# Four changes of order in a recommendation tower: the last softmax, the last store of a half, the gelu splits and the first transfers

**Profile.** How to read it: one execution, slowest core, us unless ns; L and a number is a source line. 1 busy time by engine, 2 the same in 40 slices (tenths; PEclk the granted TensorE clock), 3 DMA queues, 4 the chain that set the end, 5 groups by cost and what they waited for, 6 DMA issues and landing times.

```text
span 3110.2 us, 35646 instructions
## 1 busy us (share of the span) xinstructions
PE 3026.7 (97%) x13096; PEld 2294.0 (74%) x13096; DVE 1250.4 (40%) x1692; ACT 1050.9 (34%) x1304; POOL 1029.9 (33%) x518
## 2 busy tenths in 40 slices
PE   8999999999899999999999999979999999999998
PEld 6878888788787788878878888868888744444443
DVE  3140001400013100141058888863232259999922
ACT  1232111322123211233167887833434222222222
POOL 3434444364343444436421212143333501011010
PEclk9999999999999999999999999989999999999999
DMA  4323333253223333325320101122222411111310
GB/s 171 101 96 117 118 109 105 98 168 123 96 98 105 112 120 109 103 97 166 125 75 28 54 27 34 54 78 85 78 84 79 158 41 48 41 54 41 112 61 0
DMA packets 142149, 277.64 MB, mean 89 GB/s; under 512 B 10721, under 2 KB 82657, under 8 KB 141154
## 3 DMA queue, kind: packets, MB, share of 16 engines
q1 hardware_dynamic: 101042, 246.73, 24.3%
q10 hardware_dynamic: 39984, 29.52, 2.9%
q0 software_dynamic: 1024, 0.07, 0.0%
HBM read 235.38 MB, written 40.90 MB: 89 GB/s over the span
## 4 chain that ended last, share of the span: by engine, by line
PE 71%; issue 17%; POOL 9%; DVE 2%; ACT 0%; POOLq 0%; ACTq 0%; DVEq 0%
PE ps L296 16%; PE ps L297 16%; PE ps L298 16%; PE ps L1574 14%; POOL w_lo L855 8%; PE ps L1623 4%; PE ps L1514 2%; PE ps L1665 1%; PE ps L1638 1%; DVE u_t L1111 1%; POOL x_lo L855 1%; PE ps L1677 0%; DVE hT_hi L969 0%; DVE hT_lo L971 0%; PE ps L1383 0%
## 5 line engine op out<-in xcount | busy, mean ns | idle before, releaser
L855 POOL TENSOR_TENSOR w_lo<-raw,w_hi 128x1024 fp32r<-128x1024 f32 x272 | 653.7, 2403 | 869.2 <-ACT w_hi L492 755.9
L492 ACT ACTIVATE w_hi<-raw 128x1024 fp32r<-128x1024 f32 x224 | 237.5, 1061 | 938.8 <-PE ps L298 938.6
L296 PE MATMUL ps<-w_hi,x_lo 128*128 128x512 f32 x1024 | 400.9, 391 | 25.4 <-POOL w_lo L855 23.2
L296 PE MATMUL ps<-hT_hi,w_lo 128*128 128x512 f32 x1024 | 405.9, 396 | 17.4 <-DVE hT_lo L971 12.7
L297 PE MATMUL ps<-hT_lo,w_hi 128*128 128x512 f32 x1024 | 400.7, 391 | 0.0
L298 PE MATMUL ps<-hT_hi,w_hi 128*128 128x512 f32 x1024 | 400.6, 391 | 0.0
L298 PE MATMUL ps<-w_hi,x_hi 128*128 128x512 f32 x1024 | 400.1, 391 | 0.0
L297 PE MATMUL ps<-w_lo,x_hi 128*128 128x512 f32 x1024 | 400.1, 391 | 0.0
L992 DVE TENSOR_TENSOR h<-ps,b1row 128x512 f32<-128x512 f32 x64 | 39.7, 683 | 640.3 <-PE ps L298 640.3
L1027 DVE TENSOR_SCALAR stage<-ps,colt 128x512 f32<-128x512 f32 x64 | 48.1, 751 | 614.7 <-PE ps L298 614.7
L296 PEld LDWEIGHTS ps<-w_hi,x_lo 128*128 128x128 f32 x1024 | 193.4, 189 | 66.7 <-POOL w_lo L855 23.6
(11 more groups left out here) (163 smaller groups left out, 4892.4 us busy)
## 6 DMA issues: line engine op xcount, KB each, us to landing
raw<-in_w_units SPq DMA_DIRECT2D x272, 512.0 KB, 3.5
raw<-s_T SPq DMA_DIRECT2D x64, 512.0 KB, 4.5
s_T<-stage ACTq DMA_DIRECT2D x64, 256.0 KB, 2.3
at_T<-out_st SPq DMA_DIRECT2D x64, 256.0 KB, 2.3
at_t<-at_T SPq DMA_DIRECT2D x32, 512.0 KB, 3.3
raw<-in_x_units SPq DMA_DIRECT2D x24, 512.0 KB, 3.5
h<-in_x_units ACTq DMA_DIRECT2D x8, 512.0 KB, 10.3
b1row<-in_b ACTq DMA_DIRECT2D x16, 256.0 KB, 3.4
```

The lines of the kernel that those rows point to most:

```text
L296: pe.matmul(out, ll, rh, start=start, stop=False)
L492: act.activation(w_hi[u_slot(u, static)][:, :], raw[static % RAW][:, :], ACT.Identity).then_inc(hi_done, 1)
L855: pool.tensor_tensor(lo, raw[slot][:, :].rearrange("p (k b) -> p k b", k=2) if len(lo.shape) == 3 else raw[slot][:, :], hi.bitcast(F32), A ...
```

**Old kernel.**

- median of 3 runs: 3110.44 us (3109.31 to 3110.68)
- profiled execution, its own time: 3112.94 us
- span of its records: 3110.2 us
- mean granted TensorE clock: 0.991 of full
- PE (TensorE matmul) busy: 3026.7 us, 97%
- VectorE, ScalarE, GpSimd busy: 40%, 34%, 33%
- chain that ended last, by engine: PE 71%, issue 17%, POOL 9%, DVE 2%

**Task.**

```python
x = r_x                                  # (1024, 2048) float32, batch of 1024
def enc(W1, b1, g, be, W2, b2):          # two of these: er and ei; 2048 -> 2048 -> 4*512
    h = gelu(ln(x @ W1.T + b1, g, be))
    return (h @ W2.T + b2).reshape(1024, 4, 512)
sr, si = enc(er...), enc(ei...)
# complex attention over the 4 tokens, 8 heads of 64
ar = einsum('bhnd,bhmd->bhnm', qr, kr) + einsum(..., qi, ki)
ai = einsum(..., qi, kr) - einsum(..., qr, ki)
w  = softmax(sqrt(ar**2 + ai**2 + 1e-8) * 64**-0.5)
out_r, out_i = einsum('bhnm,bhmd->bhnd', w, vr), einsum(..., w, vi)
attn_r, attn_i = out_r @ Wo_r.T + bo_r, out_i @ Wo_i.T + bo_i
# per-token complex 512x512 matrices, pairwise cosines of phases times strength (embeddings),
# normalisation, a complex measurement, a dense layer with layer norm and gelu -> z
h = relu(concatenate([z, r_x], 1) @ W_top1 + b_top1)
y = relu(h @ W_top2 + b_top2) @ W_top3
```

**Change tried.** Four things are reordered. (1) VectorE and ScalarE run the softmax of the last batch tile (tile 7) after the value tile 0 instead of ahead of it, and GpSimd's wait for it moves from tile 1 to tile 7; TensorE's order stays. (2) ScalarE's last store of `s_T` in a half is issued in the next pass, behind its second weight unit, as it was already between the two encoders; TensorE's wait for the last evacuations becomes one per bank, and the loop over the halves is unrolled. (3) VectorE splits gelu chunks 0 to 3 ahead of the first top evacuation instead of 0 and 1, ScalarE does that first evacuation itself and later rounds the second weight unit after gelu 3 instead of after gelu 1; the other top evacuations and stores move back. (4) ScalarE issues two of the eight first x transfers; SyncE issues two weight units, waits for the first, and then issues the other x transfers with weight units between them; TensorE runs three matmuls on zeros and ScalarE one activation at the start.

```diff
...
-            with sp.Fori(0, HALVES) as half:
+            for u in range(2):
+                load(U_X + u, w_units[0, u], u)
+            sp.wait_ge(raw_in[0], U_X // RAW * 16 + 16)
+            for u in range(2, U_X):
+                sp.dma_start(x_raw[:, 2 * u:2 * u + 2, :], x_units[0, u].rearrange("p (k b) -> p k b", k=2)).then_inc(x_in[u], 16)
+                if u in (3, 5):
+                    load(U_X + u // 2 + 1, w_units[0, u // 2 + 1], u // 2 + 1)
+
+            for half in range(HALVES):
                 for e in range(2):
                     fixed = X_FROM
-                    with sp.Fori(0, fixed // RAW) as g:
+                    with sp.Fori(0 if half + e else 1, fixed // RAW) as g:
                         for s in range(RAW):
...
-            for u in range(U_X):
+            for u in range(2):
                 act.dma_start(x_raw[:, 2 * u:2 * u + 2, :], x_units[0, u].rearrange("p (k b) -> p k b", k=2)).then_inc(x_in[u], 16)
+            act.wait_ge(warm, 1)
+            act.activation(gel[1][:, 0:P], gel[0][:, 0:P], ACT.Identity)
             act.dma_start(colt[:, :], cols).then_inc(consts_in, 16)
...
-            with act.Fori(0, HALVES) as half:
+            for half in range(HALVES):
                 for e in range(2):
...
-                    def store_s(oc, n, kd, en=e):
-
-                        act.wait_ge(s_evac, half * (2 * OC) + en * OC + oc + 2)
-                        dst = s_T[en, bass.ds(half * BT, BT), :, kd, n, :].rearrange("t p b -> p t b")
+                    def store_s(oc, n, kd, en=e, hf=half):
+
+                        act.wait_ge(s_evac, hf * (2 * OC) + en * OC + oc + 2)
+                        dst = s_T[en, hf * BT:hf * BT + BT, :, kd, n, :].rearrange("t p b -> p t b")
                         act.dma_start(dst, stage[kd % 2][:, :].rearrange("p (t b) -> p t b", t=BT)).then_inc(st_out[kd % 2], 16)
...
-                                    store_s(OC - 1, N - 1, KD - 1, 0)
+                                    store_s(OC - 1, N - 1, KD - 1, 1 - e, half if e else half - 1)
                                 if j == 2:
...
-                    if e == 0:
+                    if e == 0 and half == 0:
                         with act.Fori(0, HC // 2) as hp:
...
                     def store_top(c):
-                        act.wait_ge(top_evac, it(4) + c + 1)
-                        act.dma_start(top_part[e, c, :, bass.ds(half * HB, HB)], stage[c % 2][:, :]).then_inc(st_out[c % 2], 16)
+                        act.wait_ge(top_evac, it(3) + c)
+                        act.dma_start(top_part[e, c, :, half * HB:half * HB + HB], stage[c % 2][:, :]).then_inc(st_out[c % 2], 16)
...
                                        scale=col(e * C_ENC + C_G + k), bias=col(e * C_ENC + C_BE + k)).then_inc(gelu_done, 1)
-                        if k == 1:
+                        if k == 3:
+
+                            act.wait_ge(w_used, it(U_PASS) + CREDIT_W + U_ENC1 + U_TOP)
+                            act.wait_ge(st_out[0], it(160) + 16)
+                            act.activation(stage[0][:, :], ps[:, 0, :], ACT.Identity).then_inc(top_first, 1)
                             high(half, e, u2 + 1, u2 + 1)
-                        if k in (2, 4, 6, 8):
-                            store_top(k // 2 - 1)
+                        if k == 4:
+                            act.wait_ge(top_first, it(1) + 1)
+                            act.dma_start(top_part[e, 0, :, half * HB:half * HB + HB], stage[0][:, :]).then_inc(st_out[0], 16)
+                        if k == 6:
+                            store_top(1)
                         if k == 11:
...
                     high(half, e, u2 + 3, u2 + 3)
+                    store_top(2)
+                    store_top(3)
...
                                 store_s(og * 4 + q - 1, og, q - 1)
-                    if e == 1:
+                    if e == 1 and half == HALVES - 1:
                         store_s(OC - 1, N - 1, KD - 1)
...
-            for u in range(4):
-                high_vo(u)
-            act.wait_ge(soft, T * SOFT_STEPS - SOFT_STEPS + 2)
-            act.activation(mag[:, :, :], square[:, :, 0, :], ACT.Sqrt).then_inc(mag_done, 1)
-            act.wait_ge(soft, T * SOFT_STEPS - SOFT_STEPS + 4)
-            act.activation(mag[:, :, :], mag[:, :, :], ACT.Exp, scale=HD ** -0.5).then_inc(exp_done, 1)
-            for u in range(4, U_X):
+            for u in range(U_X):
                 high_vo(u)
...
             value_tile(0)
+            act.wait_ge(soft, T * SOFT_STEPS - SOFT_STEPS + 2)
+            act.activation(mag[:, :, :], square[:, :, 0, :], ACT.Sqrt).then_inc(mag_done, 1)
+            act.wait_ge(soft, T * SOFT_STEPS - SOFT_STEPS + 4)
+            act.activation(mag[:, :, :], mag[:, :, :], ACT.Exp, scale=HD ** -0.5).then_inc(exp_done, 1)
             with act.Fori(1, T - 1) as t:
...
             wide(3, 0, 3)
-            pool.wait_ge(u_moved, 32)
-            with pool.Fori(1, T) as t:
+            with pool.Fori(1, T - 1) as t:
                 low_sv(t)
...
                     wide(t * 4 + sub, t, sub)
+            low_sv(T - 1)
+            pool.wait_ge(u_moved, 32)
+            for sub in range(SUB):
+                wide((T - 1) * 4 + sub, T - 1, sub)
...
+            dve.memset(gel[0][:, :], 0.0).then_inc(warm, 1)
             dve.sem_inc(h_evac, CREDIT_H)
...
-                    split_hidden(dve, it, 0)
-                    split_hidden(dve, it, 1)
+                    for k in range(4):
+                        split_hidden(dve, it, k)
                     dve.wait_ge(w_used, it(U_PASS) + CREDIT_W + U_ENC1 + U_TOP)
-                    for c in range(4):
+                    for c in range(1, 4):
...
                         if c == 1:
-                            for k in range(2, 6):
+                            for k in range(4, KH):
                                 split_hidden(dve, it, k)
-                    for k in range(6, KH):
-                        split_hidden(dve, it, k)
...
             turn_probs(slice(0, T - 1))
-            softmax_a(7, 1)
-            softmax_b(7)
-            softmax_c(7)
-            dve.wait_ge(soft, T * SOFT_STEPS)
-            turn_probs(slice(T - 1, T))
...
             value_tile(0)
+
+            softmax_a(7, 1)
+            softmax_b(7)
+            softmax_c(7)
+            dve.wait_ge(soft, T * SOFT_STEPS)
+            turn_probs(slice(T - 1, T))
             with dve.Fori(1, T) as t:
...
             pe.sem_inc(w_used, CREDIT_W)
-            with pe.Fori(0, HALVES) as half:
+            pe.wait_ge(warm, 1)
+            for i in range(3):
+                pe.matmul(ps[:, 7, :], gel[0][:, 0:P], gel[0][:, :], start=True, stop=True)
+            for half in range(HALVES):
                 for e in range(2):
...
                         for par in range(2):
-                            if par == 0:
-
-                                pe.wait_ge(s_evac, it(OC) + 1)
-
                             pe.wait_ge(h_evac, it(4 * HC) + hp * 8 + par * 4 + 4)
...
                                     for bt in range(BT):
+                                        if par == 0 and k == 0 and half + e:
+
+                                            pe.wait_ge(s_evac, it(OC) + 1 - BT + bt + 1)
                                         b = slice(bt * P, bt * P + P)
...
                     for oc in range(8):
-                        if oc < 4:
-                            pe.wait_ge(top_evac, it(4) + oc + 1)
+                        if oc == 0:
+                            pe.wait_ge(top_first, it(1) + 1)
+                        elif oc < 4:
+                            pe.wait_ge(top_evac, it(3) + oc)
                         else:
```

More of the change, by code:

```diff
@@ L188, in build @@
         y_row = pp_flat[0:1, KD * HB:KD * HB + B]
+        warm = sem("warm")
         consts_in = sem("consts_in")
@@ L209, in build @@
         top_evac = sem("top_evac")
+        top_first = sem("top_first")
         s_evac = sem("s_evac")
```

**Effect.** Faster: a run takes 1.7% less time than it did.

The kernel after took 3058.26 us (median of 4 runs, 3057.63 to 3059.40) beside 3110.56 us for the kernel before: ratio 0.983, 95% interval 0.9818 to 0.9842. The change is worth 52.3 us. The profiled execution of before took 3112.94 us, 2.4 us above that median, so the two traces lie a little further apart than the medians.

The account below looks back on a forecast made before the run. TensorE, busy for 97% of the span, was taken as the bound, with 83.5 us idle and low-clock stretches to win. Terms 12 + 11 + 9 + 6 = 38 us, from 3110.4 to about 3072 us, range 3060 to 3087.

Parts of the forecast that it names:

- Softmax of the last tile: Before the first v_t: moving tile 7's softmax and turning behind value tile 0 gains 12 us net of an 18.3 us wait.
- the size of what is moved: VectorE's softmax and turning of tile 7, taken as running from 2037.70 to 2052.62, 14.9 us.
- the new wait: Before tile 1's first attend: roots and exponentials following ScalarE's last evacuation cost an estimated 5 us.
- clock recovery included: At the softmax move: the net 12 us was said to contain TensorE's clock recovery, with no separate size.
- Boundary of the halves: Between the halves: deferring the store gains 9.5 us of wait on w_lo and 1.5 us of clock, 11 together.
- Gelu: Gelu stretches: twelve waits on hT_lo cost 12.7 us; two more splits in hand cover most, gaining 9 us.
- Start: Kernel start: staggering and early activation bring the first product about 4.5 us forward, warming about 1.5 us more: 6 us.
- the 1.5 us for warming products: Kernel start: warming products turn matmuls of 0.63 us into ones of 0.39, gaining about 1.5 us.

**Why the forecast had the direction right and the gain too small.**

The main cause of the measured outcome, 52.3 us, is that TensorE's idle time fell from 83.5 to 36.9 us and that most of the low clock behind its waits went too. Of the 53.4 us between the two profiles about 9 us are matmuls that no longer run at 1.2 GHz: 2.0 behind the boundary of the halves, 2.6 behind three gelu stretches, 1.0 at the first scores, 1.7 at the start of the value stage, 1.7 in the final layers, 0.2 at the start. The forecast said 38 us, from four terms. Each went like this.

**Softmax of the last tile, moved behind value tile 0: said 12 us, is 17.5 us in the traces and 18.5 us when it alone is put back in the kernel after.** Two steps failed. The first is the size of what is moved. The forecast took it as 14.9 us, up to the end of a copy at 2052.62 us, and read that end from the chain, a view which prints only its longest pieces:

```profile
2048.05 2.27 DVE u_t L1111
2050.35 2.27 DVE u_t L1111
2055.27 1.30 DVE v_t L1128 x2
```

Twelve more copies, of 0.2 us each, fill the hole before `v_t`. The moved work ran from 2037.70 to 2055.24, 17.5 us, so 2.6 us were lost in the reading. The second step, and the larger miss, is the new wait, put at 5 us between tiles 0 and 1 and found to be 0.6. The forecast gave no working for the 5. Behind value tile 0 GpSimd was idle during the copies, and all sixteen took 3.47 us:

```profile
2053.25 3.47 DVE L1132 COPY u_t<-probs 32x32 f32<-32x32 f32 x16
```

ScalarE's last evacuation of the tile began at 2046.70 us and the first v_t of the next tile at 2056.74, so the whole softmax tail took 10 us, and TensorE had work for all but 0.6 us of it. At their old 11.88 us the copies would have made that some 9 us (an estimate: 0.6 and the 8.4 us of the difference). That GpSimd was the cause was shown in the kernel before: with GpSimd held back by one added wait the copies took 3.47 us in place of 11.88, TensorE waited 9.9 us for v_t in place of 18.3, and the kernel took 3100.0 us in place of 3110.7. The Trainium skill, page SBUF — State Buffer, section Who interferes with whom, says that VectorE and GpSimd share a pair of ports as an exclusive lock, and that copies can take it; the traces agree as far as a copy of 0.2 us that lasted 2.3 us, as long as one of GpSimd's subtractions. The third part is the clock. The forecast called its 12 us net, "clock recovery included", but gave the clock no size, and its terms do not show how they make 12: the wait of 18.3 less 5 is 13.3, the moved 14.9 less 5 is 9.9. What the traces show is 18.3 less 1.5 and 0.6 of waits that are left, and 1.7 of clock, which is 17.9 and close to the 17.5 that were gained. The first sixteen products of attention took 3.72 us behind the long wait in before and 2.02 us in after:

```profile
2005.81 2.02 PE ps L1540 x16
```

**Boundary of the halves (the last store of a half deferred): said 11 us, is 11.9 us at the boundary itself, and 18.1 us when done alone in the kernel before.** The wait (9.8 us, said 9.5) and its clock (2.0 us, said 1.5) were priced well. What the forecast left out are the two other waits of the same part, 2.3 us, on the last evacuations of a pass, which became one per bank, and about 1 us in small even pieces, which may be the unrolled loops; that was not tried apart. These make about 15 us. What the 18.1 has above them lies, as far as the two profiles show, in code that the edit does not touch: two gelu stretches fewer had a fallen clock (1.8 us), and the final layers ran 1.7 us shorter.

**Gelu (two more splits ahead of the first top evacuation): said 9 us, is 11.8 us named in the traces and 14.9 us when it alone is put back in the kernel after.** The forecast looked for its 9 us in the waits on hT_lo; these gave 7.8, and 1.4 us came from the wait on the first top evacuation, which it did not name. That the two make 9.2 is in part luck. The step that failed is taking the waits as the whole cost. Behind them the clock had fallen in three passes, 0.8 to 0.9 us each and 2.6 in all, which the view of waits does not show, and some 2 us more lie between matmuls of these stretches where no wait is named. With matmuls on zeros in the same waits of the kernel before, and no wait taken away, the clock stayed at 1.00 in all four passes, the four gelu stretches were 2.6 us shorter in the trace, and the kernel was 3.1 us faster (3107.6 against 3110.7 us, interval of the ratio 0.998 to 0.9999). How often the clock falls there is not fixed: in three gelu stretches of four in before, in one of four in each of the three other kernels that kept the waits, in none of four where they were short or filled, with one trace of each kernel. What decides it in a given pass stays open. The Trainium skill, page TensorE: Matmul & The Clock Gate, section What's actually happening, says that the default state is throttled and that activity releases it; the granted clock in these traces goes between 0.50 and 1.00 in this way.

**Start (first transfers staggered, table load early, warming products): said 6 us, is 4.0 us, in the traces and when put back alone.** The first weight unit came to ScalarE at 6.02 us in place of 8.51 and the table load was done by then, but the first product began at 9.56 us, 3.8 us earlier, where 4.5 were said. The step that failed is the 1.5 us for warming products. They did raise the clock, for their own last starts were 0.42 us apart after 0.85; but they ended at 5.81 us, TensorE then waited 3.75 us, and the first real products ran at 0.50 again:

```profile
1.47 4.34 PE L1371 MATMUL ps<-gel 128*128 128x512 f32 x6 [1.47 <-DVE gel L995]
9.56 0.80 PE L298 MATMUL ps<-w_hi,x_lo 128*128 128x512 f32 x1 [3.75 <-POOL w_lo L874]
10.15 0.63 PE L299 MATMUL ps<-w_lo,x_hi 128*128 128x512 f32 x1
```

Twelve slow starts, nearly all 0.43 us apart, followed, against 13 in before and 8 where the start was put back in the kernel after.

The sum: 5.5 (softmax), 0.9 and 2.3 (boundary and last evacuations), 2.8 (gelu), less 2.0 (start), and 5.9 that were in no term, make the 15.4 us between the forecast gain and the 53.4 us of the profiles. The 5.9 are 1.0 at the first scores, 3.2 in small pieces over the passes, some 2 of them in the gelu stretches, and 1.7 in the final layers. The last is the clock in code that the change does not touch: the same 32 products took 15.66 us in the trace of before and 13.97 in that of after; in the traces of the six other kernels they took 13.97 us four times and 15.70 and 15.74 us once each. Such pieces of clock, and the gelu stretches that stayed fast with the boundary part alone, are counted in more than one comparison. That is the likely reason why the parts, when put back or done alone, add up to more (14.9 + 18.5 + 18.1 + 4.0 = 55.5 us) than the whole (52.3 us).

**What to carry to other kernels.**

Price a wait of TensorE as its length plus the slow matmuls behind it, read from the start-to-start distances after the wait: here 0.8 to 2 us for each place where the clock fell, about a fifth again on the idle time that went. Before you move work, ask what ran beside it where its duration was read, and what will run beside it in the new place; a duration taken next to another engine is not that of the instruction. Read the end of a stretch of work from a view that leaves nothing out; one that prints the longest pieces hid twelve short copies here, 2.6 us. Let filler matmuls last until the real product: those inside short waits kept the clock at 1.00, those that ended 3.75 us early bought nothing. And before a difference of 1 or 2 us is put down to an edit, look whether it lies in the stretch that was edited.

**What the runs showed of the hardware.**

- A copy of 32x32 float32 on VectorE lasted 2.3 us beside GpSimd's subtractions of 2.3 us and about 0.2 us without them; sixteen took 11.88 us and 3.47 us.
- TensorE's clock fell to 0.50 behind a few short waits in a stretch that was otherwise busy (22 us of the second pass with 18.7 us busy: 0.92 granted), in some passes and not in others; with the waits filled by matmuls on zeros (21.3 us busy in the same stretch) it was 1.00 in all four passes.
- The clock in the last 45 us differs between kernels that are the same there: the same 32 products took 13.97 us in five traces and 15.66 to 15.74 us in three.
